# q and k of an attention block as two float32r parts that are moved inside SBUF, scored two heads at a time in 64-row tiles

**Profile.** The page is one execution under the profiler, slowest core; times in us unless marked ns, Lnnn a source line. Parts: engine busy times, 40 slices in busy tenths (PEclk is TensorE's granted clock), DMA queues, the critical chain, the costliest instruction groups (busy, mean ns, idle before and its releaser), DMA issues.

```text
span 194.8 us, 3525 instructions; the slowest of 8 cores (190.4 to 194.8 us)
## 1 busy us (share of the span) xinstructions
PE 155.7 (80%) x1320; PEld 97.1 (50%) x1320; DVE 115.5 (59%) x309; ACT 80.6 (41%) x150; POOL 46.5 (24%) x110
## 2 busy tenths in 40 slices
PE   0478898939802905999999999999999999999554
PEld 0377676828701503565656454544555565555322
DVE  4697455177105007688977999989998310050781
ACT  2315757067024002111113656566475865673110
POOL 3446306075105000000000322132322441222200
PEclk9999999997985675799999999999999999999995
DMA  5889203978999977987840004940000000000002
GB/s 158 241 263 241 75 0 85 207 231 179 211 258 209 221 178 208 225 222 202 196 88 3 0 0 110 198 190 1 4 0 3 2 5 0 3 3 0 0 2 108
DMA packets 13241, 22.08 MB, mean 113 GB/s; under 512 B 2272, under 2 KB 8928, under 8 KB 12584
## 3 DMA queue, kind: packets, MB, share of 16 engines
q1 hardware_dynamic: 13160, 21.85, 43.9%
q10 hardware_dynamic: 64, 0.01, 0.1%
HBM read 15.79 MB, written 5.24 MB: 108 GB/s over the span
## 4 chain that ended last, share of the span: by engine, by line
PE 52%; DMA 15%; DVE 14%; SPq 6%; ACT 5%; POOL 4%; issue 3%; ACTq 0%; POOLq 0%
DMA k_parts<-split 12%; PE banks L951 12%; PE banks L1055 12%; PE banks L1006 11%; PE banks L1040 7%; PE banks L1063 4%; SPq L415 4%; DVE junk L754 3%; POOL w_lo L499 2%; DMA ks<-in_x 2%; POOL ln_rstd L492 2%; PE banks L962 1%; DVE ln_stat L685 1%; DVE xT_lo L698 1%; DVE split L805 1%
## 5 line engine op out<-in xcount | busy, mean ns | idle before, releaser
L651 ACT ACTIVATE pt<-banks 128x512 f32<-128x512 f32 (+3 forms) x72 | 41.8, 598 | 19.2 <-PE banks L1040 18.8
L754 DVE CUSTOM_DVE_ANT_0 junk<-banks,strip 128x512 bf16<-128x512 f32 x64 | 42.7, 686 | 5.1 <-PE banks L951 4.6
L951 PE MATMUL banks<-ks,qs 96*128 96x512 bf16 x96 | 38.5, 404 | 7.8 <-DVE mx L754 7.6
L527 POOL TENSOR_SCALAR_AFFINE_SELECT pt<-pt 32x128 f32<-32x128 f32 x64 | 19.6, 308 | 91.7 <-ACT pt L651 91.2
L1055 PE MATMUL banks<-pt,vg 128*32 128x128 f32 (+7 forms) x576 | 30.3, 284 | 0.7 <-ACT oT L619 0.6
L1040 PE MATMUL banks<-qs,ks 106*128 106x128 bf16 (+7 forms) x288 | 28.4, 219 | 0.1
L1040 PEld LDWEIGHTS banks<-qs,ks 106*128 106x128 bf16 x288 | 20.7, 98 | 10.4 <-issue 4.0
L757 DVE TENSOR_REDUCE mx<-banks 128x1 f32<-128x512 f32 x32 | 22.0, 688 | 3.8 <-PE banks L951 3.6
L951 PEld LDWEIGHTS banks<-ks,qs 96*128 96x128 bf16 x96 | 9.5, 99 | 28.0 <-DVE mx L754 14.1
L798 DVE SCALAR_TENSOR_TENSOR rest<-banks,bias_qk,split 128x512 f32<-128x512 f32 (+1 forms) x12 | 7.9, 656 | 23.7 <-ACT split L568 23.7
L1006 PE MATMUL banks<-wv_hi,xT_hi 128*128 128x512 f32 x32 | 14.0, 555 | 9.0 <-POOL wv_lo L504 9.0
(11 more groups left out here) (96 smaller groups left out, 197.0 us busy)
## 6 DMA issues: line engine op xcount, KB each, us to landing
ks<-k_parts SPq DMA_DIRECT2D x24, 256.0 KB, 5.5
k_parts<-split SPq DMA_DIRECT2D x8, 384.0 KB, 7.3
ks<-in_x SPq DMA_DIRECT2D x8, 256.0 KB, 5.9
qs<-q_terms SPq DMA_DIRECT2D x4, 384.0 KB, 7.8
ks<-in_wk SPq DMA_DIRECT2D x4, 256.0 KB, 6.4
ks<-in_wq SPq DMA_DIRECT2D x4, 256.0 KB, 7.3
ks<-in_wv SPq DMA_DIRECT2D x1, 1024.0 KB, 10.9
wo_sb<-in_wo SPq DMA_DIRECT2D x1, 1024.0 KB, 8.3
```

What stands on the lines that cost most here:

```text
L527: pool.affine_select(out=blk, in_=blk, compare_op=ALU.is_ge, fill=0.0, base=0, pattern=[[0, HG], [1, OWN]], channel_multiplier=-1).then_in ...
L651: act.activation(dst, src, ACT.Exp, scale=Q_SCALE).then_inc(s_exp, 1)
L754: dve.tensor_tensor_reduce(junk[:, AT[x] % RING, :], ring_bank(x), strip[:, :], 1.0, LOW, ALU.add, ALU.max, dst).then_inc(s_emptied, 1)
L951: pe.matmul(bank, qs[0:TERMS, t, j, i * P:(i + 1) * P], ks(t)[0:TERMS, j, c * CH:(c + 1) * CH], start=True, stop=True).then_inc(s_filled, 1)
```

**Starting point.**

| what | value |
|---|---|
| time, median of 3 runs | 196.93 us (196.88 to 197.45) |
| profiled execution, its time | 196.6 us |
| its span, slowest core | 194.8 us (cores 190.4 to 194.8) |
| TensorE matmul busy | 155.7 us (80%), 1320 instructions |
| VectorE busy | 115.5 us (59%) |
| ScalarE busy | 80.6 us (41%) |
| GpSimd busy | 46.5 us (24%) |
| DMA | 22.08 MB, of it HBM read 15.79 MB, written 5.24 MB |

**Reference program.**

```python
def layernorm(x):                      # eps 1e-5, no scale or shift
    return (x - mean(x)) / sqrt(var(x) + eps)

# x is (2, 1024, 512) float32; 32 heads of 16
h = layernorm(x)
q, k, v = (h @ W.T + b for W, b in ((Wq, bq), (Wk, bk), (Wv, bv)))
scores = einsum('bhqd,bhkd->bhqk', q, k) / sqrt(16)
scores = where(causal, scores, -inf)
x = x + softmax(scores) @ v @ Wo.T + bo          # heads joined
flat = layernorm(x)
probs = softmax(flat @ router_w.T + router_b)    # 8 experts
w = the two largest probs of a row, divided by their sum, else 0
hw = einsum('nd,erd->ner', flat, A) * w[:, :, None]
out = x + einsum('ner,eor->no', hw, Bm) * 0.5
```

**Change tried.** q and k are cut into two float32r parts of 4 bytes in place of three bf16 parts. A head's stack has 64 rows: 16 dims times three products of parts and a fourth slot, which holds -1 in k and, in two of 16 places, the parts of the row maximum in q. Two heads lie one above the other in the 128 partitions, and their matmuls stand next to each other in the program. The parts are moved from SBUF to SBUF, one transfer for each product, with no DRAM tensor between. The mask rows go: keys of the diagonal block that lie behind the core's own 32 rows are cut after exp, by a GpSimd multiplication with 0 or 1 ahead of the causal cut. The V projections keep their order, but now begin after the seventh projection and lie among those of k and q; row maximum units begin there too, and 16 of the next round's 24 (12 before) come ahead of the steps. x and the weights are still staged in memory that stacks 2 and 3 take later. In the last round the ring has two banks, and the scores of a step use two PSUM banks throughout.

The diff, cut to its core:

```diff
-PARTS = 3
-Q_PART = (0, 0, 0, 1, 1, 2)
-K_PART = (0, 1, 2, 0, 1, 0)
-TERMS = HD * len(Q_PART)
-MASK_ROW = TERMS
-MAX_ROW = MASK_ROW + TT
-MROWS = 2
-ROWS = MAX_ROW + MROWS
-NTERMS = len(Q_PART)
-PROJ = ([("k", 0, 0), ("k", 1, 0), ("k", 2, 0), ("k", 0, 1), ("q", 0, 0), ("k", 1, 1), ("q", 1, 0),
-         ("k", 2, 1), ("q", 2, 0), ("k", 3, 0), ("k", 3, 1), ("q", 3, 0)]
-        + [("v", i, 0) for i in range(TT)])
...
+PARTS = 2
+Q_PART = (0, 0, 1)
+K_PART = (0, 1, 0)
+TERMS = len(Q_PART)
+SLOTS = TERMS + 1
+HALF = P // 2
+MAX_ROWS = (TERMS, TERMS + 32)
+HP = HT // 2
+PROJ = [("k", 0, 0), ("k", 1, 0), ("k", 2, 0), ("k", 0, 1), ("q", 0, 0), ("k", 1, 1), ("q", 1, 0),
+        ("v", 0, 0), ("v", 1, 0), ("k", 2, 1), ("q", 2, 0), ("v", 2, 0), ("v", 3, 0),
+        ("k", 3, 0), ("k", 3, 1), ("q", 3, 0), ("v", 4, 0), ("v", 5, 0), ("v", 6, 0), ("v", 7, 0)]
 NPROJ = len(PROJ)
-NSPLIT = sum(kind != "v" for kind, _, _ in PROJ)
+CUTS = [u for u in range(NPROJ) if PROJ[u][0] != "v"]
+NSPLIT = len(CUTS)
 PROJ_BANK, PROJ_BANKS = 2, 4
-SB = 4
+SB = 6
...
-CUT_AFTER = {3: [("w", 4)], 4: [("w", 5)], 5: [("w", 6)], 6: [("wv", 0)], 7: [("w", 7)], 8: [("wv", 1)], 9: [("wv", 2)], 10: [("wv", 3)]}
+CUT_AFTER = {2: [("wv", 0)], 3: [("w", 4), ("wv", 1)], 4: [("wv", 2)], 5: [("w", 5), ("wv", 3)], 6: [("w", 6), ("w", 7)]}
 def place_before(n):
...
 NU = len(UNITS)
 LAST_UNITS = TT - 1
-EARLY = 12
+EARLY = 16
@@ -145,7 +162,20 @@
-FIRST_UNITS, ROOMS = NSPLIT, (4, 5, 5, 5, 5, 5, 5, 3)
+ROOMS = {7: 4, 8: 4, 9: 2, 10: 2, 11: 4, 12: 4, 13: 2, 14: 2, 15: 2, 16: 4, 17: 4, 18: 4, 19: 4}
...
-    k_parts = nc.dram_tensor("k_parts", [NT, PARTS, P, L], BF16).ap()
-    q_terms = nc.dram_tensor("q_terms", [NT, len(Q_PART), P, NQ], BF16).ap()
...
-        qs = sb("qs", [P, NT, HT, NQ], BF16)
-        stacks = [sb(f"ks{t}", [P, HT, L], BF16) for t in range(NT)]
-        x_in = stacks[2][:, :, :].rearrange("p j l -> p (j l)").bitcast(F32).rearrange("p (i d) -> p i d", i=TT)
-        staged = stacks[3][:, :, :].rearrange("p j l -> p (j l)").bitcast(F32).rearrange("p (i d) -> p i d", d=D)
-        w_stage, wv_stage = staged[:, 0:STAGE, :], staged[:, STAGE:STAGE + KC, :]
+        qs = sb("qs", [P, NT, HP, NQ], F32R)
+        stacks = [sb(f"ks{t}", [P, HP, L], F32R) for t in range(NT // 2)]
+        with ExitStack() as first:
+            x_in = first.enter_context(nc.sbuf_tensor("x_in", [P, TT, D], F32))
+            w_stage = first.enter_context(nc.sbuf_tensor("w_stage", [P, STAGE, D], F32))
+            wv_stage = first.enter_context(nc.sbuf_tensor("wv_stage", [P, KC, D], F32))
+        stacks += [sb(f"ks{t}", [P, HP, L], F32R) for t in range(NT // 2, NT)]
...
-            split = sb_early("split", [P, SB, PARTS, CH], BF16)
-            kpos_row, kpos_all = sb_early("kpos_row", [P, CH]), sb_early("kpos_all", [TT, L])
+            split = sb_early("split", [P, SB, PARTS, CH], F32R)
+            kpos_row = sb_early("kpos_row", [P, CH])
         pt = sb("pt", [P, PB, HG, NQ])
...
@@ -373,95 +399,81 @@
...
             sp.dma_start(kpos_row[:, :], kpos[0:CH].rearrange("(a n) -> a n", a=1).to_broadcast([P, CH])).then_inc(s_pos, 16)
-            sp.dma_start(kpos_all[:, :], kpos.rearrange("(a n) -> a n", a=1).to_broadcast([TT, L])).then_inc(s_pos, 16)
+            sp.dma_start(kpos_col[:, :], kpos[0:P].rearrange("(n a) -> n a", a=1)).then_inc(s_pos, 16)
             sp.dma_start(qpos_col[:, :], qpos[0:P].rearrange("(n a) -> n a", a=1)).then_inc(s_pos, 16)
-            sp.dma_start(qpos_blocks[:, :], qpos.rearrange("(a n) -> a n", a=TT)).then_inc(s_pos, 16)
-            sp.dma_start(wv_stage[:, :, :], wv).then_inc(s_wv, 16)
...
-                             q_rows[:, :].unsqueeze(1).to_broadcast([TT, HT, NQ])).then_inc(s_rows[t], 16)
-            def store_parts(u):
+            sp.dma_start(qpos_last[:, :], qpos[OWN - 1:OWN].rearrange("(a n) -> a n", a=1).to_broadcast([P, 1])).then_inc(s_pos, 16)
+            def move_parts(u):
                 kind, t, c = PROJ[u]
-                sp.wait_ge(s_q1, u + 1)
-                sp.wait_ge(s_q3, u + 1)
-                if kind == "k":
-                    dst = k_parts[t, :, :, c * CH:(c + 1) * CH].rearrange("n p l -> p n l")
-                    sp.dma_start(dst, split[:, u % SB, :, :]).then_inc(s_parts[u % SB], 16)
-                    return
-                for part in range(PARTS):
-                    n0, n = Q_PART.index(part), Q_PART.count(part)
-                    dst = q_terms[t, n0:n0 + n, :, :].rearrange("n p l -> p n l")
-                    src = split[:, u % SB, part:part + 1, 0:NQ].to_broadcast([P, n, NQ])
-                    sp.dma_start(dst, src).then_inc(s_parts[u % SB], 16)
-            def parts_are_stored(kind, t):
-                for u in range(NPROJ):
-                    if PROJ[u][:2] == (kind, t):
-                        sp.wait_ge(s_parts[u % SB], stored_upto(u))
-                sp.nop(nofuse=True)
-            def load_stack(t):
-                parts_are_stored("k", t)
-                for n in range(NTERMS):
-                    src = k_parts[t, K_PART[n], :, :].rearrange("(d j) l -> d j l", j=HT)
-                    sp.dma_start(ks(t)[n:TERMS:NTERMS], src).then_inc(s_stack[t], 16)
-                parts_are_stored("q", t)
-                src = q_terms[t].rearrange("n (d j) l -> d n (j l)", j=HT)
...
+            load_weight(4)
+            sp.wait_ge(s_minus, 1)
+            sp.wait_ge(s_zero, 1)
+            for n, u in enumerate(CUTS):
+                if n == 1:
+                    load_weight(5)
+                if n == 2:
+                    sp.wait_ge(s_xh, ACT_NORMS)
+                    sp.wait_ge(s_xh_late, TT - ACT_NORMS)
+                if n == 5:
+                    copy_minus_ones(1)
+                    load_weight(6)
+                if PROJ[u][:2] == ("k", 3) and PROJ[u][2] == 0:
+                    sp.wait_ge(s_whi, len(PIECES))
+                    sp.wait_ge(s_wlo, len(PIECES))
+                    sp.wait_ge(s_vhi, KC)
+                    sp.wait_ge(s_vlo, KC)
+                move_parts(u)
+                if n == 6:
+                    load_weight(7)
+                    sp.dma_start(bv_col[:, :], bv).then_inc(s_small, 16)
+                    sp.dma_start(rb_row[:, :], rb.to_broadcast([P, E])).then_inc(s_small, 16)
+            copy_minus_ones(2)
+            copy_minus_ones(3)
...
             sp.wait_ge(s_proj, NPROJ)
-            for u in range(NSPLIT - SB, NSPLIT):
-                sp.wait_ge(s_parts[u % SB], stored_upto(u))
-            load_max_rows(sp, 1)
+            for n in range(NSPLIT - SB, NSPLIT):
+                sp.wait_ge(s_moved[n % SB], moved_upto(n))
             for i in range(QT):
                 sp.dma_start(xq_sb[:, i, :], xq[i * P:(i + 1) * P, :]).then_inc(s_xq, 16)
             sp.dma_start(bo_row[:, :], bo.to_broadcast([P, D])).then_inc(s_xq, 16)
+            load_max_rows(1)
             sp.dma_start(wo_sb[:, :, :], wo).then_inc(s_wo, 16)
             sp.dma_start(down_sb[:, :, :], down).then_inc(s_late, 16)
             sp.dma_start(lb_sb[:, :], lb).then_inc(s_late, 16)
             for t in range(2, NT):
-                load_max_rows(sp, t)
+                load_max_rows(t)
             for n, (i, c0, c1) in enumerate(UPS):
...
+                    blk = pt[:, p % PB, :, 0:OWN]
+                    pool.tensor_scalar(blk, blk, -LOW, seen[:, 0:1], ALU.min, ALU.mult).then_inc(s_seen, 1)
+                    pool.wait_ge(s_seen, sum(DIAG[:p + 1]))
                     blk = pt[0:OWN, p % PB, :, 0:OWN]
                     pool.affine_select(out=blk, in_=blk, compare_op=ALU.is_ge, fill=0.0, base=0,
                                        pattern=[[0, HG], [1, OWN]], channel_multiplier=-1).then_inc(s_mask, 1)
@@ -545,7 +556,7 @@
             def weight_high(n):
...
+            def cut_high(u):
                 kind, t, _ = PROJ[u]
-                w = CH if kind == "k" else NQ
+                n, w = CUTS.index(u), CH if kind == "k" else NQ
                 act.wait_ge(s_proj, u + 1)
-                if u >= SB:
-                    act.wait_ge(s_parts[u % SB], stored_upto(u - SB))
+                if n >= SB:
+                    act.wait_ge(s_moved[n % SB], moved_upto(n - SB))
                 if u == 0:
                     act.wait_ge(s_bias, 2 * 16)
-                act.activation(split[:, u % SB, 0, 0:w], banks[:, PROJ_BANK + u % PROJ_BANKS, 0:w], ACT.Identity,
-                               bias=bias_qk[:, "qk".index(kind), t:t + 1], scale=1.0).then_inc(s_q1, 1)
-            def part_2(u):
-                w = CH if PROJ[u][0] == "k" else NQ
-                act.wait_ge(s_r1, u + 1)
-                act.activation(split[:, u % SB, 1, 0:w], rest[:, u % 2, 0:w], ACT.Copy).then_inc(s_q2, 1)
+                act.activation(split[:, n % SB, 0, 0:w], banks[:, PROJ_BANK + u % PROJ_BANKS, 0:w], ACT.Identity,
+                               bias=bias_qk[:, "qk".index(kind), t:t + 1], scale=1.0).then_inc(s_hi, 1)
+            def copy_v(u):
```

(158 more changed lines are left out.)

212 lines of the change are left out of this document (83 added, 129 removed).

**Forecast.** A DMA round trip was taken to set the pace before the steps, with VectorE and TensorE both close to full from 106 to 150 us; 196.9 - 22 - 3 + 5 = 177 us, range 169 to 188.

**After the run.** New time over old: 1.152, so slower.

The changed kernel takes 227.72 us (median of 4 runs, 225.47 to 228.40) against 196.99 us for the kernel before (median of 4 runs): a ratio of 1.152, 95% interval 1.143 to 1.160. It is slower by about 31 us, where 20 us less were forecast.

What follows compares the result with a forecast made beforehand.

Steps and rivals of the forecast that it cites:

- The front part: Up to the first step: no DRAM round trip, V projections fill the TensorE; steps begin near 84 us instead of 106, minus 22.
- The clock in the steps: The steps' granted TensorE clock: the forecast's sum had no term for a change of it.
- 0.1 us a step in the last 24 steps: Last 24 steps: heavier float32r weight loads that nothing hides, part of the plus 5 us.
- the 3 us that moving four row maxima ahead was to bring: From 106 to 150 us, VectorE and TensorE close to full: four of 60 row maxima move ahead, minus 3 us.
- it and some waits 2 us: In the steps: added GpSimd masking and waits cost 2 us, part of the plus 5 us.
- The way to slower: Steps: float32r matmuls under 256 columns stream four times longer, 64-row tiles don't overlap; plus 29 us, 203 us; slower 0.06.
- some 2 us more: The steps: minus 3 us for row maxima moved ahead, plus 5 for float32r weight loads, GpSimd masking and waits.

**Why the prediction was wrong.**

**The main cause.** The changed kernel is slower because its score matmuls in the steps are float32r and stand in 64-row tiles, and with both together the TensorE's granted clock, once it has fallen to 0.50 (1.2 GHz), stays there for the rest of the steps. On the slowest core that was from 88 us to the end of the steps at 203 us; the steps took 119.1 us from the first score to the last product with v, against 71.5 us before. Each half undone alone brings the clock back within the steps: with two bf16 parts in the same tiles the kernel took 192.6 us, with float32r over 128 rows, so that each matmul sums two heads, 206.2 us, against 227.7 us. With the kernel's float32r tiles kept and GpSimd's multiplication left out it stayed at 227.5 us. The other seven cores fell only when the last of the four rounds of steps began, at 139 to 144 us, and had a shorter loss: the scores of that round took 36.8 us on one of them against 19.6 us before, those of the three rounds ahead of it, at full clock, 55.2 against 50.8 us. The price of the clock shows between cores with the same instructions: without the multiplication, six cores of one execution took 195.9 to 198.3 us at mean clocks of 0.863 to 0.872 and two 225.3 and 225.4 us at 0.715, and in another execution one core held 0.924 and took 188.8 us.

**The front part was nearly right.** The forecast let the steps begin near 84 us instead of 106, since the DRAM round trip goes and V projections fill the TensorE. They began at 84.4 to 87.8 us on the eight cores, and the TensorE was busy 35.00 of 35.00 us from 40 to 75 us on every one of them.

**The clock in the steps was taken as given.** This is the step that failed. The sum counted the steps at the clock of 1.00 that they had had, and gave the clock no term. The trace of before showed less than 1.00 up to 150 us only where the TensorE had waited for DMA, and so I read a busy TensorE as a safe one. After the change it is shown busy 44.00 of 44.00 us at 0.50 on the slowest core, and without the multiplication the clock of another core fell at 143 us after some 14 us in which its only wait was one of 0.3 us. The Trainium skill's page "TensorE: Matmul & The Clock Gate", section "The HAM clock gate", describes the same two levels, with activity releasing the slow one; its practical advice is to leave no idle gaps. The levels agree with the trace, 1.00 and 0.50 of 2.4 GHz. The advice did not suffice here, and the measurement decides: the two stretches just named have next to no gaps to close.

**float32r was priced in the wrong place and too low.** I gave it 0.1 us a step in the last 24 steps, 2.4 us. Exchanging it for bf16 is worth 35.1 us. Part of it is there at full clock: the load of a score matmul's weights takes 186 ns against 95 ns in bf16, and in the same tiles four matmuls of 128 columns are followed by the next group after 0.37 us against 0.22 us. The trace of before had float32r loads of 189 ns in a projection beside the 98 ns of its bf16 scores, so the size of a load could be read ahead. In the first three rounds, groups of 8 steps took 8.3 to 10.1 us at full clock, where before they took 8.1 to 9.1, so the 3 us that moving four row maxima ahead was to bring never showed; with bf16 parts and no multiplication these rounds took 48.1 us on a core that stayed at 1.00, against 50.8 us before, and there it showed. The same page of the Trainium skill, section "Weight-path perf modes", says that a fast weight load applies to 128 weight columns of a type that is not FP32; the measured factor of two between bf16 and float32r fits that, if float32r counts as FP32 there.

**GpSimd's multiplication was also too small.** I gave it and some waits 2 us. It takes 0.71 us a step beside the 0.31 us of the causal cut, together nearly the 1.1 us of a step (a group of 8 took up to 9.1 us before). Alone on the kernel before it costs 12.2 us (208.6 against 196.4), and in the version with bf16 parts 15.6 us. With float32r tiles it costs the slowest core nothing: at half clock the TensorE is busy 44.00 of 44.00 us and GpSimd 24.84, so GpSimd is no longer the bound. Two losses that lie on top of each other don't add, so the 35.1 and 15.6 us hold in this order only: the exchange of the type first, the multiplication left out after it.

**The way to slower was named, with the wrong mechanism.** It let float32r matmuls of few columns run four times as long, in tiles that don't overlap, and ended at 203 us. That was a supposition; no row of the kernel before showed it. Its 144 columns are also the mean of the first 48 steps only; over all 72 it is 128. The runs say no to both halves: with matmuls over all 128 rows, four of 128 columns took 0.57 us and four of 96 took 0.58 us, where four cycles a column would make 0.85 us of the former, and in 64-row tiles four of 128 columns took 0.37 us, so the tiles do overlap. What I had not thought of was a price through weight loads and clock.

**With the two mis-sized parts taken out the total comes close, in part by luck.** Two bf16 parts, in place of float32r, and no multiplication took 176.96 us against the 177 us forecast for the whole. But the terms did not come in one by one: on the slowest core of that version the steps began 19.4 us earlier (86.1 against 105.5 us), where 22 were forecast, and took 69.6 us from the first score to the last against 70.4 before, where some 2 us more were forecast. The two misses cancel. That version also moves half the bytes, and its diagonal blocks are cut less.

**What stays open.** Why one core falls at 88 us and others only at 139 to 144 was not settled: both kinds had the same instructions, and which core it is changes from execution to execution. Nor do the runs show by what float32r and the tiles together hold the clock down, only that it takes both; and no run kept float32r tiles at full clock through the last round.

**What to carry to other kernels.**

Before a type or a tiling changes on a TensorE that is busy all the time, ask what the clock will do: look in the trace for stretches of the new kind of matmul, read their granted clock and the length of their weight loads, and don't take a full busy share as a promise of 2.4 GHz. Where both the type and the tile change, measure them apart: here either alone let the clock come back, and the two together did not. And price every operation added to a pipeline per step against the step: one of 0.71 us in steps of 1.1 us makes its engine the next bound, even on one that was 24% busy before.

**What the runs showed of the hardware that was not expected.**

- The clock's state has a memory: the same mix of instructions ran at 1.00 from 86 to 142 us on core 3 and at 0.50 in the same steps on core 0. On core 0 groups of 8 steps took 14.7 to 14.8 us.
- In each of four combinations of type and rows the clock fell in the steps of some kernel, with bf16 over 106 rows only once the multiplication was added. It came back after 10 to 11 us with bf16 over 106 rows, 6 to 18 us with bf16 over 64 (the falls from 131 us on), 14 to 24 us with float32r over 128, and in the two profiled runs with float32r over 64 on none of 16 cores before the end of the steps.
- A float32r load of 128 weight columns took 186 ns over 64 rows and 192 ns over 128, a bf16 one 94 to 98 ns over 64 or 106: the type sets it, not the rows.
- Four float32r score matmuls in 64-row tiles were followed by the next group after 0.37, 0.36, 0.34 and 0.32 us with 128, 96, 64 and 32 columns (kernel without the multiplication, core 0, 138 to 141 us): a quarter of the columns saves 0.05 us.
